# K and Q scratch by head, V and sources in on-chip order, attention's first loads in another order

## The edit

K scratch and Q scratch become arrays by head, part and row, with the parts of K in reverse order, so that the blocks of 16 partitions that lie next to each other on the chip are neighbours in memory too: the key blocks and the query blocks of a head each come by three transfers, of three, two and one part. The scratch of x1, sources and V has the order of the tile on the chip (chunk, partition, four tokens, width), so a partition's four rows of a chunk are one piece of 4 KB instead of four of 1 KB. A core's own chunk is then 128 pieces of 4 KB, gathered by one indirect DMA instead of four. Q's six blocks are stored by six transfers instead of three. In attention ScalarE issues the queries of heads 0 and 1 only; those of the other heads come on SyncE's queue, after keys 0, keys 1, V and keys 2. TensorE waits for the keys of head b + 2 (and, for head 2, the rest of the queries) right before the first maximum job of that head, no longer at the start of head b.

```diff
-        self.x1 = nc.dram_tensor("x1_scratch", (T, D), F32).ap()      # src and v alike
+        self.x1 = nc.dram_tensor("x1_scratch", (NCH, P, TT, D), F32).ap()
-        self.q = nc.dram_tensor("q_scratch", (SPLITS, D, CH), BF16).ap()
-        self.k = nc.dram_tensor("k_scratch", (SPLITS, D, T), BF16).ap()
+        self.q = nc.dram_tensor("q_scratch", (H, SPLITS, HD, CH), BF16).ap()
+        self.k = nc.dram_tensor("k_scratch", (H, SPLITS, HD, T), BF16).ap()
+    def own_rows(self, rows):
+        return rows.rearrange("c p t d -> (c p) (t d)")
...
# state stage, stores
-                sp.dma_start(token_rows(scr.v, c), value_rows(c)).then_inc(v_out, 16)      # x1, src alike
+                sp.dma_start(scr.v[c], value_rows(c)).then_inc(v_out, 16)
-                        sp.dma_start(scr.k[n, j * P:(j + 1) * P, c * CH:(c + 1) * CH],
+                        sp.dma_start(scr.k[j * HEADS_TILE:(j + 1) * HEADS_TILE, SPLITS - 1 - n, :, c * CH:(c + 1) * CH],
-                sp.dma_start(scr.q[n].rearrange("(j p) t -> p j t", p=P), q_parts[n]).then_inc(q_out, 16)
+                for j in range(KT):
+                    sp.dma_start(scr.q[j * HEADS_TILE:(j + 1) * HEADS_TILE, n, :, :],
+                                 q_parts[n][:, j, :]).then_inc(q_out, 16)
...
# own rows, in the state stage (attention's two gathers alike)
-            for t in range(TT):
-                nc.gpsimd.indirect_dma_start(
-                    out=own_src[:, t, :], out_offset=None, in_=scr.src,
-                    in_offset=bass.IndirectOffsetOnAxis(ap=own_tokens[:, t:t + 1], axis=0)).then_inc(own_src_in, 16)
+            nc.gpsimd.indirect_dma_start(
+                out=own_src.rearrange("p t d -> p (t d)"), out_offset=None, in_=scr.own_rows(scr.src),
+                in_offset=bass.IndirectOffsetOnAxis(ap=own_tokens[:, 0:1], axis=0)).then_inc(own_src_in, 16)
...
-QUERY_PARTS = 0, 0, 0, 1, 1, 2
-KEY_PARTS = 0, 1, 2, 0, 1, 0
+PART_GROUPS = (0, SPLITS), (SPLITS * HD, SPLITS - 1), ((2 * SPLITS - 1) * HD, SPLITS - 2)
+FIRST_QUERIES = 2
...
# attention, SyncE
-                for i, n in enumerate(KEY_PARTS):
-                    sp.dma_start(kst[i * HD:(i + 1) * HD, h % KEY_SLOTS * T:(h % KEY_SLOTS + 1) * T],
-                                 scr.k[n, h * HD:(h + 1) * HD, :]).then_inc(k_in[h % KEY_SLOTS], 16)
+                for n, (row, parts) in enumerate(PART_GROUPS):
+                    sp.dma_start(kst[row:row + parts * HD, h % KEY_SLOTS * T:(h % KEY_SLOTS + 1) * T],
+                                 scr.k[h, n:SPLITS, :, :].rearrange("n r t -> (n r) t")).then_inc(k_in[h % KEY_SLOTS], 16)
             load_keys(0)
             load_keys(1)
-            sp.dma_start(vtok[:, :, :], scr.v.rearrange("(t p) d -> p t d", p=P)).then_inc(v_in, 16)
-            for h in range(2, KEY_SLOTS):
+            sp.dma_start(vtok[:, :, :].rearrange("p (c t) d -> p c t d", c=NCH),
+                         scr.v.rearrange("c p t d -> p c t d")).then_inc(v_in, 16)
+            load_keys(2)
+            for row, parts in PART_GROUPS:
+                sp.dma_start(qst[row:row + parts * HD, FIRST_QUERIES * CH:].rearrange("r (h t) -> r h t", t=CH),
+                             scr.q[FIRST_QUERIES:, 0:parts, :, :].rearrange("h n r t -> (n r) h t")).then_inc(q_more_in, 16)
+            for h in range(3, KEY_SLOTS):
                 load_keys(h)
...
# attention, ScalarE
-            for i, n in enumerate(QUERY_PARTS):
-                act.dma_start(qst[i * HD:(i + 1) * HD, 0:CH], scr.q[n, 0:HD, :]).then_inc(q_in, 16)
-            for i, n in enumerate(QUERY_PARTS):
-                act.dma_start(qst[i * HD:(i + 1) * HD, CH:].rearrange("r (h t) -> r h t", t=CH),
-                              scr.q[n, HD:, :].rearrange("(h r) t -> r h t", r=HD)).then_inc(q_more_in, 16)
+            for h in range(FIRST_QUERIES):
+                for row, parts in PART_GROUPS:
+                    act.dma_start(qst[row:row + parts * HD, h * CH:(h + 1) * CH],
+                                  scr.q[h, 0:parts, :, :].rearrange("n r t -> (n r) t")).then_inc(q_in[h], 16)
...
# attention, TensorE, one_head
-                if b + 2 < NB:
-                    keys_landed(pe, b + 2)
...
                         if jobs:
+                            if jobs[0] == (b + 2, 0):
+                                if b + 2 == FIRST_QUERIES:
+                                    pe.wait_ge(q_more_in, 16 * len(PART_GROUPS))
+                                keys_landed(pe, b + 2)
                             max_job(*jobs.pop(0))
```

More of the change, by code:

```diff
@@ L43 @@
 VW = 32
+HEADS_TILE = P // HD
 NB = H
@@ L59, in __init__ @@
     def __init__(self, nc):
-        self.x1 = nc.dram_tensor("x1_scratch", (T, D), F32).ap()
-        self.src = nc.dram_tensor("src_scratch", (T, D), F32).ap()
-        self.v = nc.dram_tensor("v_scratch", (T, D), F32).ap()
+        self.x1 = nc.dram_tensor("x1_scratch", (NCH, P, TT, D), F32).ap()
+        self.src = nc.dram_tensor("src_scratch", (NCH, P, TT, D), F32).ap()
+        self.v = nc.dram_tensor("v_scratch", (NCH, P, TT, D), F32).ap()
         self.rows = nc.dram_tensor("rows_scratch", (NCH, PART_STEP, CH), F32).ap()
-        self.q = nc.dram_tensor("q_scratch", (SPLITS, D, CH), BF16).ap()
-        self.k = nc.dram_tensor("k_scratch", (SPLITS, D, T), BF16).ap()
+        self.q = nc.dram_tensor("q_scratch", (H, SPLITS, HD, CH), BF16).ap()
+        self.k = nc.dram_tensor("k_scratch", (H, SPLITS, HD, T), BF16).ap()
+    def own_rows(self, rows):
+        return rows.rearrange("c p t d -> (c p) (t d)")
 def inverse_deviations(nc, pool, sems, n, mv, powers):
@@ L204, in mamba_stage @@
         old = NCH % 2
-        own_src, own_srcT, q_full = xin, dx[:, old, 0:KT, :], delta[:, old, 0:KT, :]
+        own_src, own_srcT, q_full = xin[:, :, :], dx[:, old, 0:KT, :], delta[:, old, 0:KT, :]
         w_q = dx[:, old, KT:2 * KT, 0:D]
         q_parts = [dBx[:, 0, n, :].bitcast(BF16).rearrange("p (j t) -> p j t", j=KT) for n in range(SPLITS)]
-        own_tokens = sb("own_tokens", [P, TT], U32)
+        own_tokens = sb("own_tokens", [P, 1], U32)
         q_b = sb("q_b", [P, KT])
@@ L320, in store_x1 @@
                 sp.wait_ge(x1_ready, c + 1)
-                sp.dma_start(token_rows(scr.x1, c), x1_rows(c)[:, :, :]).then_inc(x1_out, 16)
+                sp.dma_start(scr.x1[c], x1_rows(c)[:, :, :]).then_inc(x1_out, 16)
             def store_src(c):
                 sp.wait_ge(normal[SRC], TT * (c + 1))
-                sp.dma_start(token_rows(scr.src, c), srcc[:, :, :]).then_inc(src_out, 16)
+                sp.dma_start(scr.src[c], srcc[:, :, :]).then_inc(src_out, 16)
             def store_v(c):
                 sp.wait_ge(v_ready, 2 * (c + 1))
-                sp.dma_start(token_rows(scr.v, c), value_rows(c)).then_inc(v_out, 16)
+                sp.dma_start(scr.v[c], value_rows(c)).then_inc(v_out, 16)
             def store_k(c):
@@ L385, in _ @@
                 sp.wait_ge(out_sem, 16 * count * NCH)
-            sp.wait_ge(q_out, 16 * SPLITS)
+            sp.wait_ge(q_out, 16 * SPLITS * KT)
         @block.gpsimd
@@ L1283, in _ @@
             pe.wait_ge(gated, NCH)
-            pe.wait_ge(own_src_in, 16 * TT)
+            pe.wait_ge(own_src_in, 16)
             for k in range(KT):
@@ L1382, in attention_stage @@
         SCORES, MAXES, OUT, SMALL = 0, 3, 6, 7
-        (zeroed, ones_set, consts, vh_set, rows_in, own_rows_in, own_biased, q_in, q_more_in, v_in, vh_ready, scored, exp_done, pv_done, max_scored,
+        (zeroed, ones_set, consts, vh_set, rows_in, own_rows_in, own_biased, q_more_in, v_in, vh_ready, scored, exp_done, pv_done, max_scored,
          max_done, negated, parts_done, max_rows, rows_ready, oT_ready, summed, inverted, normal, early_moved,
          weights_in) = [sem(n) for n in (
-             "zeroed ones_set consts vh_set rows_in own_rows_in own_biased q_in q_more_in v_in vh_ready scored exp_done pv_done max_scored "
+             "zeroed ones_set consts vh_set rows_in own_rows_in own_biased q_more_in v_in vh_ready scored exp_done pv_done max_scored "
              "max_done negated parts_done max_rows rows_ready oT_ready summed inverted normal early_moved "
@@ L1390, in attention_stage @@
         k_in = [sem(f"k_in_{n}") for n in range(KEY_SLOTS)]
+        q_in = [sem(f"q_in_{n}") for n in range(FIRST_QUERIES)]
         weight_loads = own.loads(a)
@@ L1394, in keys_landed @@
         def keys_landed(engine, h):
-            engine.wait_ge(k_in[h % KEY_SLOTS], 16 * TERMS * (h // KEY_SLOTS + 1))
+            engine.wait_ge(k_in[h % KEY_SLOTS], 16 * len(PART_GROUPS) * (h // KEY_SLOTS + 1))
         @block.sync
@@ L1442, in _ @@
                     for dst, src in ((own.src, scr.src), (own.x1, scr.x1)):
[L1443 to L1448, removed]
+                        nc.gpsimd.indirect_dma_start(
+                            out=dst[:, :, :].rearrange("p t d -> p (t d)"), out_offset=None, in_=scr.own_rows(src),
```

(9 more changed lines are left out.)

## The computation

```python
# first block, h over all 4096 tokens, 512 channels, 16 states
dA = exp(delta[:, :, None] * A); h = dA * h + (delta * x)[:, :, None] * B
y = einsum('bds,bs->bd', h, C) + x * Dp
x1 = x + layernorm(out_proj(y * silu(z)) + residual)
# second block
src = layernorm(x1)
q, k, v = (src @ W + b).reshape(B, T, 16, 16)          # for Wq, Wk, Wv
probs = softmax(einsum('bqhd,bkhd->bhqk', q, k) * 16 ** -0.5)
x = ln(src + einsum('bhqk,bkhd->bqhd', probs, v) @ Wo + bo)
out = x1 + layernorm(ln(x + sum over the two best experts of w_e * (relu(x @ W1_e + b1_e) @ W2_e + b2_e)))
```

## Baseline

| | us |
|---|---|
| median of 3 runs | 1704.66 |
| lowest and highest run | 1703.37, 1720.29 |
| profiled execution, its own time | 1702.64 |
| its span in the trace (slowest core) | 1700.9 |
| state stage, to the barrier | about 1105.5 |
| first attention matmul | 1115.39 |

### Its profile

The page is one execution under the profiler, slowest core; times in us unless marked ns, Lnnn a source line. Parts: engine busy times, 40 slices in busy tenths (PEclk is TensorE's granted clock), DMA queues, the critical chain, the costliest instruction groups (busy, mean ns, idle before and its releaser), DMA issues. The chain is left out here.

```text
span 1700.9 us, 22931 instructions; the slowest of 8 cores (1688.5 to 1700.9 us)
## 1 busy us (share of the span) xinstructions
PE 1295.8 (76%) x8380; PEld 504.4 (30%) x8380; DVE 1358.8 (80%) x1706; ACT 1014.4 (60%) x1731; POOL 871.9 (51%) x435
## 2 busy tenths in 40 slices
PE   5467676886777767767767447468989999996996
PEld 2122232332322322322322113212323333323665
DVE  3698998998998998998998997276978888861213
ACT  3667567667668668668668445205757777773220
POOL 3477787887887887888878886130010000000000
PEclk9596796786996996987987658758999999997998
DMA  3131232231231242232231322299232122100000
GB/s 82 46 90 42 62 89 64 75 106 64 75 106 65 75 106 82 67 95 83 78 98 56 108 79 75 86 185 254 39 53 38 19 38 38 20 1 1 1 0 12
DMA packets 72639, 117.08 MB, mean 69 GB/s; under 512 B 9272, under 2 KB 49600, under 8 KB 70992
## 3 DMA queue, kind: packets, MB, share of 16 engines
q1 hardware_dynamic: 70224, 112.48, 25.1%
q10 hardware_dynamic: 1728, 1.57, 0.7%
q0 software_dynamic: 576, 1.57, 0.4%
HBM read 94.89 MB, written 20.71 MB: 68 GB/s over the span
## 5 line engine op out<-in xcount | busy, mean ns | idle before, releaser
L632 DVE TENSOR_TENSOR_SCAN mamba_hs<-m_bank,mamba_carry,mamba_dBx 128x512 f32<-128x512 f32 x512 | 621.3, 1261 | 24.5 <-issue 22.8
L509 POOL TENSOR_TENSOR mamba_hc<-mamba_hs,mamba_c_rows 128x2048 f32<-128x2048 f32 x127 | 587.4, 4625 | 94.4 <-DVE mamba_hs L632 59.0
L878 ACT ACTIVATE m_bank<-mamba_delta,mamba_a_neg 128x512 f32<-128x512 f32 x512 | 353.2, 691 | 283.2 <-DVE mamba_hs L632 280.8
L1480 ACT ACTIVATE attention_probs<-attention_bank 128x512 f32<-128x512 f32 x512 | 268.4, 603 | 150.8 <-PE attention_bank L1569 146.7
L618 DVE TENSOR_TENSOR mamba_dBx<-m_bank,mamba_dx 128x1536 f32<-128x1536 f32 (+1 forms) x128 | 247.3, 1932 | 21.5 <-PE m_bank L1113 21.4
L1135 PE MATMUL m_bank<-mamba_hc,mamba_ident 32*32 32x512 f32 x4096 | 177.6, 726 | 77.4 <-POOL mamba_hc L509 74.2
L1578 PE MATMUL attention_bank<-attention_kst,attention_qst 96*128 96x512 bf16 x512 | 206.0, 406 | 21.4 <-DMA attention_kst<-k_scratch 17.1
L1569 PE MATMUL attention_bank<-attention_qst,attention_kst 99*128 99x512 bf16 x512 | 194.5, 388 | 16.0 <-DMA attention_kst<-k_scratch 8.1
L1439 POOL COPY attention_vh<-attention_vtok 128x512 f32<-128x512 f32 x16 | 9.7, 612 | 365.9 <-PE attention_bank L1592 335.8
L1509 DVE TENSOR_REDUCE attention_mx<-attention_bank 128x1 f32<-128x512 f32 x256 | 160.5, 683 | 35.9 <-PE attention_bank L1578 32.0
L1509 DVE TENSOR_REDUCE attention_mx_early<-attention_bank 128x1 f32<-128x512 f32 x256 | 163.1, 683 | 17.7 <-PE attention_bank L1578 14.2
(11 more groups left out here) (194 smaller groups left out, 1581.6 us busy)
## 6 DMA issues: line engine op xcount, KB each, us to landing
mamba_c_rows<-rows_scratch SPq DMA_DIRECT2D x64, 512.0 KB, 4.0
mamba_b_rows<-rows_scratch SPq DMA_DIRECT2D x80, 256.0 KB, 5.2
attention_kst<-k_scratch SPq DMA_DIRECT2D x96, 128.0 KB, 5.0
k_scratch<-mamba_k_parts SPq DMA_DIRECT2D x48, 128.0 KB, 5.6
mamba_xin<-in_x SPq DMA_DIRECT2D x8, 512.0 KB, 7.1
src_scratch<-mamba_srcc SPq DMA_DIRECT2D x8, 512.0 KB, 2.9
v_scratch<-mamba_xn SPq DMA_DIRECT2D x8, 512.0 KB, 5.7
attention_vtok<-v_scratch SPq DMA_DIRECT2D x1, 4096.0 KB, 39.7
```

What stands on the lines that cost most here:

```text
L509: nc.gpsimd.tensor_tensor(hc[:, u % 2, :, :], hs[:, u % 2, :, :], c_rows[:, n % C_SLOTS, u % C_GROUP:u % C_GROUP + 1, :].broadcast_to((P, ...
L632: nc.vector.tensor_tensor_scan(hs[:, u % 2, ct, :], bank[:, DA_BANKS[n % 2], :], dBx[:, u % 2, ct, :], carry[:, u % NS, ct:ct + 1], ALU.mu ...
L878: nc.scalar.activation(bank[:, DA_BANKS[n % 2], :], delta[:, c % 2, ct, :], ACT.Exp, scale=a_neg[:, ct, s:s + 1]).then_inc(dA_ready, 1)
L1480: nc.scalar.activation(probs[:, n // 2 % NP, n % 2, :], bank[:, SCORES + n % RING, :], ACT.Exp, scale=float(HD) ** -0.5).then_inc(exp_done, 1)
```

## Measured

Change in run time: -1.2%.

The kernel after takes 1687.38 us (median of 4 runs, 1685.99 to 1689.4). Beside it the kernel before took 1703.37 to 1720.29 us in three runs and 1795.8 us in one; the ratio is 0.9881, with a 95% interval of 0.9835 to 0.9927. The profiled execution took 1686.22 us.

What follows compares the result with a forecast made beforehand. The hand-over from state stage to attention, where TensorE waits four times for a transfer, was taken as the bound; 1.5 + 3 + 2.4 + 8.1 = 15 us off 1704.7 gave 1689.5 us, 8 in 10 between 1680 and 1699.

Steps and rivals of the forecast that it cites:

- four terms: Hand-over from state stage to attention: gather 1.5, first keys 3, queries 2.4 and head 2's keys 8.1 us, 15 us saved.
- the largest term: Head 0 of attention: TensorE's wait of 8.13 us for head 2's keys goes, as they are needed only 16 pairs in.
- with 4 KB rows I expect V tens of us earlier: Loads at attention's start: V, landing at 1151.31 us after a 39.7 us load, comes tens of us earlier with 4 KB rows.
- one gather in place of four gives about 1.5 us: End of the state stage: about 1.5 of the 2.73 us wait saved, as ScalarE and the stores of Q follow.
- The first keys: Attention's start: head 0's 768 KB at up to 350 GB/s land an estimated 3 us sooner; the wait was 17.09 us.
- The query wait: Hand-over: the 2.41 us wait for the rest of the queries goes, since head 1 needs only its own small load.
- Outside the hand-over the prediction counted nothing: Elsewhere the scan on VectorE or TensorE itself sets the pace and the change leaves both alone, so no gain counted.
- The named way to the other side: Job (2, 0): V keeps its 39.7 us, the query load behind adds 20 or more; some 23 us wait, about 1713 us.

## Afterwards

### Why the time came out inside the predicted range

The prediction said 1689.5 us out of four terms, 15 us in all, at the hand-over from the state stage to attention. The time was 1687.4 us, 17 us below the 1704.7 it started from, and about 20 us below the kernel before by the ratio (0.9881) and by a longer series of 17 runs (1707.5 us). The terms were partly wrong and partly missing. On the mean of the cores the hand-over, from the last output projection to the end of head 0, got 10.2 us shorter and not 15, and up to 6.7 us came from a place that the prediction counted at nothing, the gathers told below. That the sum still lies close is in part luck.

The main cause is the one named as the largest term: TensorE stood still in head 0 for head 2's keys. Predicted were 8.1 us, read from the slowest core; over the eight cores the wait was 3.8 to 8.1 us, 6.6 on the mean, and head 0 got 7.7 us shorter. Right, and shown: with only the wait moved, behind the first 16 pairs of products, the kernel before took 1699.3 us instead of 1707.5, and head 0 26.9 us instead of 34.0. The reason given was only half of it. With the wait at its old place in the new kernel no wait came back either, since the keys were in by then (1692.0 us).

The step "with 4 KB rows I expect V tens of us earlier" came out in its size, 20 us on the mean, and fell in its reason. With V's rows back at 1 KB and the new order of loads kept, V landed 23.1 us after its issue on the mean of the cores, with 4 KB rows 21.6, before 39.0: the rows give 1.5 us. Nor was the low rate of 71 to 190 GB/s one of the 1 KB rows: in the new order they ran near 350 GB/s. With K and Q by part V landed after 22.5 us, and with the wait moved alone after 38.6. What is left is the order: before, ScalarE's queue issued the large query load at the same time, and now it follows V and head 2's keys. That was not tried alone. The Trainium skill (DMA: Bandwidth & Descriptors, Issuing engines are not separate DMA queues) says that transfers started by different engines run interleaved on the same 16 transfer engines; the landing times agree.

The step "one gather in place of four gives about 1.5 us" of the state stage's end was right for the gather and missed what the change does to the stores in front of the barrier. The stage's end came 1.3 us later, not 1.5 earlier. With K and Q scratch put back by part, and Q's three stores with them, it came 1.7 us earlier than before (47.4 instead of 49.1 us from the last output projection), so the layout by head costs 3.0 us. Of these, 1.7 are SyncE's: the last six K stores took it 3.8 us to issue instead of 2.8, and the Q stores, six for three, 0.7 us more. The other 1.3 are the last V store behind them, issued 5.0 instead of 3.7 us before attention's start: the stores by head kept the transfer engines at 0.4 to 0.5, where those by part reach 0.6 to 0.9. The Trainium skill (DMA: Bandwidth & Descriptors, Why a DMA increments its semaphore by 16 and not by 1) says that such a transfer uses the largest number of engines up to 16 that divides both sides' outermost counts. Here the outermost count of the target is 8 heads; the trace agrees with half of the engines in its share, though it names no engine.

The first keys were put at 3 us sooner and came 1.7 us sooner, 1.4 of them from the layout by head with three transfers (with six it was 9.6 us from attention's start, against 8.2, and 10.0 before). The query wait was put at 2.4 us and gave 1.8.

Outside the hand-over the prediction counted nothing, because VectorE or TensorE sets the pace there. That step failed: in the kernel before, the cores of one die stood still for 2 to 4 us during the eight gathers of own rows, issued behind the copy of V for head 4, then ran at the 1.2 GHz level for up to 5 us, and the slowest core sets the time. With one gather of 4 KB pieces for each of the two tensors no core did so. Splitting those two gathers back into eight of 1 KB pieces, with all else kept, brought the gap back on one die and cost 6.7 us (1694.1 against 1687.4 us); issuing the eight six heads later moved the gap from about 1240 to about 1385 us. The median core gained 14 of the 20 us, and the slowest core came 6 us nearer to it. Of the 6.7 us that the split gathers cost, 5.2 are in that distance (8.3 instead of 3.1 us). With the hand-over's 10 us some 3 of the 20 are not assigned. Why only the cores of one die stop, and what they wait for, stays open.

The named way to the other side, V as slow as before and the query load behind it, did not come: with 1 KB rows V was not slow, and none of the eight cores has a wait of TensorE for a transfer after its first score.

### What to carry to other kernels

Place a wait right before the first instruction that needs the data: one moved line gave 8 us, and the rest of the loads' rework was not needed for it. When a transfer is slow to land, look at what is issued beside it on another queue, and not only at its piece size: 4 KB instead of 1 KB gave 1.5 us here, everything else that changed around the load 16. Where the slowest of several cores is the metric, compare each stretch over all cores: a cost that falls on one die only is not to be seen in a page of one core, and a scratch layout made for the reader should be checked on the writer's side too, in the share of busy transfer engines and in the time that issuing the stores takes.

### What the runs showed of the hardware that was not expected

- A train of eight indirect gathers of 128 pieces of 1 KB, issued by GpSimd within about 10 us, stopped TensorE, ScalarE and VectorE together for 2.0 to 4.7 us on all cores of one die, and on none of the other, in all five profiled kernels that had it (before, and four of the experiments); which die it was differed (die 0 once, die 1 four times). With two gathers of 4 KB pieces, the same bytes, none of the 24 cores of three kernels showed it; number and piece size were changed together. After the gap the clock granted was the lower level for some 3 to 5 us (0.50, 0.59 and 0.70 on average over the next 5 us of three cores).
- 4 MB into 128 partitions took 23.1 us from issue to landing in pieces of 1 KB and 21.6 us in pieces of 4 KB (means of eight cores), while other transfers shared the engines; in the fastest slices of these loads the rate was 346 to 351 and 402 to 411 GB/s on the cores shown.
- Stores whose target has 8 as its outermost count held the transfer engines' mean share at 0.4 to 0.5, and six of them took SyncE 3.8 us to issue. Stores of the same bytes with 128 rows as outermost count took 2.8 us.
